# The last phase of a gated two-layer block: VectorE instead of GpSimd rounds the input tile

### What is the reference?

```python
def fp4_quant_dequant(x):                      # blocks of 16 along the last dim
    scale = jnp.max(jnp.abs(xb), axis=-1, keepdims=True) / 6.0
    scale = jnp.maximum(scale, jnp.float32(1e-12))
    xn = xb / scale
    idx = jnp.searchsorted(_MID, jnp.abs(xn))
    q = _GRID[idx] * jnp.sign(xn) * scale
...
gate = fp4_linear(x, w_gate)                   # x (8192, 128), w_gate, w_up (352, 128)
y = fp4_linear(x, w_up)
h = jax.nn.silu(gate) * y
return fp4_linear(h, w_down)                   # w_down (128, 352)
...
x = x + jnp.tanh(g_ffn[1]) * _L1_ffn_ref(_layernorm(x, axis=-1), ...)
```

### What does the change do?

The three rounding operations of the x tile leave the program of GpSimd. VectorE does the addition after the one for h, and the subtraction and the multiplication as its last operations of the step, behind the residual addition. The wait for the transposes of the previous pair moves along to the multiplication. The operations, their operands and the semaphores that they raise are the same.

```diff
--- before.py
+++ after.py
@@ -1663,9 +1663,6 @@
                     nc.gpsimd.tensor_tensor(rstd[:, b, :, :], var_eps[:, b, :, :],
                                             M["minus_half"][:, 0:1].unsqueeze(1).to_broadcast([P, 2, 1]),
                                             ALU.pow).then_inc(rs.sem, 1)
-                for a in x_arrays(s):
-                    pool.wait_ge(xt.sem, xt.count(s.back(1)))
-                    round_off(nc.gpsimd, pool, a)
                 for a in h_arrays(s):
                     pool.wait_ge(ht.sem, ht.count(s.back(1)))
                     pool.wait_ge(a.sem, a.count(7))
@@ -1780,12 +1777,21 @@
                 for a in h:
                     dve.wait_ge(a.sem, a.count(6))
                     v.tensor_tensor(a.r, a.t, a.c, ALU.add).then_inc(a.sem, 1)
+                for a in x:
+                    dve.wait_ge(a.sem, a.count(6))
+                    v.tensor_tensor(a.r, a.t, a.c, ALU.add).then_inc(a.end.sem, 1)
                 if lag(s, 6):
                     dve.wait_ge(down.sem, down.count(s))
                     x2 = two(s.back(6))
                     v.scalar_tensor_tensor(out=x2, in0=y_ps[:, 0:2 * P].rearrange("p (u d) -> p u d", d=D),
                                            scalar=M["tanh_g"][:, 3:4], in1=x2, op0=ALU.mult, op1=ALU.add)\
                         .then_inc(x_done.sem, 1)
+                for a in x:
+                    dve.wait_ge(a.end.sem, a.end.count(s, 1))
+                    v.tensor_tensor(a.r, a.r, a.c, ALU.subtract).then_inc(a.end.sem, 1)
+                    dve.wait_ge(a.end.sem, a.end.count(s, 2))
+                    dve.wait_ge(xt.sem, xt.count(s.back(1)))
+                    v.tensor_tensor(a.out, a.r, a.each_scale, ALU.mult).then_inc(a.end.sem, 1)
             run_steps(dve, (8, NP), LAST, body)
```

### What does the profiler show before the change?

How to read it: one execution, slowest core, us unless ns; L and a number is a source line. 1 busy time by engine, 2 the same in 40 slices (tenths; PEclk the granted TensorE clock), 3 DMA queues, 4 the chain that set the end, 5 groups by cost and what they waited for, 6 DMA issues and landing times. The chain is left out here.

```text
span 1968.1 us, 46206 instructions
## 1 busy us (share of the span) xinstructions
PE 1527.5 (78%) x11754; PEld 1026.5 (52%) x11755; DVE 1398.6 (71%) x4346; ACT 830.9 (42%) x1925; POOL 1141.8 (58%) x1327
## 2 busy tenths in 40 slices
PE   3998988998883708888997388888888788566666
PEld 1655555555552408778997144444444444355454
DVE  5687767777776118999444567767676767899997
ACT  1654544545441304445554144444444445333332
POOL 2037777777776721111111777777777773588885
PEclk9998988889995959999999588888888889799998
DMA  4411121211112664555665222222222221000000
GB/s 162 106 34 59 58 59 56 60 56 58 58 50 105 213 165 144 166 163 167 186 193 160 62 69 68 64 68 65 68 65 67 65 68 35 4 17 16 13 16 22
DMA packets 249277, 163.88 MB, mean 83 GB/s; under 512 B 95489, under 2 KB 234114, under 8 KB 248322
## 3 DMA queue, kind: packets, MB, share of 16 engines
q1 hardware_dynamic: 137714, 55.63, 10.4%
q0 software_dynamic: 28160, 57.73, 9.8%
q10 hardware_dynamic: 83344, 49.81, 8.7%
HBM read 91.75 MB, written 71.31 MB: 83 GB/s over the span
## 5 line engine op out<-in xcount | busy, mean ns | idle before, releaser
L371 POOL DMA_INDIRECT rows<-rows_out,slot x384 | 371.7, 968 | 150.0 <-issue 100.1
L356 POOL DMA_INDIRECT rows_in<-to_send,slot x324 | 317.0, 978 | 128.3 <-issue 83.3
L402 PE MATMUL score_ps<-k_sb,q_sb 128*64 128x512 f32 x1024 | 308.6, 685 | 0.0
L632 DVE SCALAR_TENSOR_TENSOR x_all<-rows,weights,x_all 128x128 f32 (+1 forms) x384 | 133.1, 347 | 157.6 <-DMA rows<-rows_out,slot 148.0
L435 PEld LDWEIGHTS pt_ps<-const_sb,probs 128*128 128x128 f32 x1024 | 113.4, 147 | 233.8 <-issue 229.6
L1215 POOL DMA_DIRECT2D xin<-rows_in x112 | 59.9, 535 | 293.7 <-issue 263.1
L810 DVE TENSOR_REDUCE neg_max<-score_ps 128x8 bf16<-128x512 f32 x256 | 171.2, 685 | 30.7 <-PE score_ps L402 30.6
L584 ACT ACTIVATE probs<-score_ps 128x512 f32<-128x512 f32 x256 | 142.7, 595 | 88.3 <-PE score_ps L412 86.6
L435 PE MATMUL pt_ps<-const_sb,probs 128*128 128x128 f32 x1024 | 177.3, 298 | 2.1 <-ACT probs_t L554 1.6
L481 PE MATMUL b_ps<-v_sb,probs_t 128*64 128x18 f32 x4096 | 161.2, 217 | 1.3 <-ACT probs_t L557 0.2
L481 PEld LDWEIGHTS b_ps<-v_sb,probs_t 128*64 128x64 f32 x4096 | 142.2, 143 | 30.1 <-issue 21.8
(11 more groups left out here) (238 smaller groups left out, 3510.3 us busy)
## 6 DMA issues: line engine op xcount, KB each, us to landing
rows_out<-yout ACTq DMA_DIRECT2D x112, 256.0 KB, 2.7
xin<-rows_in SPq DMA_DIRECT2D x336, 64.0 KB, 2.0
cx<-in_ctx SPq DMA_DIRECT2D x256, 64.0 KB, 2.0
xin<-rows_in POOLq DMA_DIRECT2D x112, 64.0 KB, 2.2
rows<-rows_out,slot POOLq DMA_INDIRECT x384
rows_in<-to_send,slot POOLq DMA_INDIRECT x324, 2.2
x_all<-in_x SPq DMA_DIRECT2D x4, 1024.0 KB, 9.9
rows_in<-zeros ACTq DMA_DIRECT2D x4, 1024.0 KB, 5.8
```

The lines of the kernel that those rows point to most:

```text
L356: pool.indirect_dma_start(M["rows_in"][:, :], bass.IndirectOffsetOnAxis(ap=slot[:, s.k % 4, j:j + 1], axis=0), to_send[:, s.k % 4, :], Non ...
L371: pool.indirect_dma_start(rows[:, s.k % 2, j, :], None, M["rows_out"][:, :], bass.IndirectOffsetOnAxis(ap=slot4[:, s.k % 4, j:j + 1], axis ...
L402: mm = pe.matmul(score_ps[64 * c:64 * c + 64, b, r, :], q_sb[:, b ^ 1, r, 64 * c:64 * c + 64], k_sb[:, b ^ 1, c, :, :], start=(layer == 1) ...
L632: v.scalar_tensor_tensor(out=xt, in0=rows[:, b, n - 1, :], scalar=at_tile(M["weights"], t)[:, n - 1:n], in1=xt, op0=ALU.mult, op1=ALU.add) ...
```

### How fast was the old version?

| | before |
|---|---|
| time, median of 3 (lowest to highest) | 1972.24 us (1971.25 to 1972.37) |
| profiled execution: own time, span | 1969.8 us, 1968.1 us |
| VectorE (DVE) busy over the span | 1398.6 us (71%) |
| GpSimd (POOL) busy over the span | 1141.8 us (58%) |
| TensorE (PE) busy over the span | 1527.5 us (78%) |
| first and last residual addition (L1786) of the last phase | 1718.0 us, 1965.4 us |
| two of them in the middle, one step apart | 1801.48 us, 1809.83 us |

### What was expected?

VectorE was taken to bound the last phase; 1.1 + 2.6 - 1.4 = 2.3 us a step over 29 steps made 65 us, some end steps paying less. Forecast 2032 us, 8 times in 10 between 1998 and 2046.

### What happened to the run time?

The kernel now needs 2.8% more time.

The changed kernel takes 2027.08 us (median of 5 runs, 2022.62 to 2028.95) against 1972.24 us: 54.8 us more, ratio 1.0276, 95% interval 1.0265 to 1.0288. It is slower. The profiled execution has a span of 2025.2 us.

The account below looks back on a forecast made before the run.

Parts of the forecast that it names:

- VectorE bounds the phase: Last phase, steady step: VectorE's instructions stand back to back over 8.35 us, while GpSimd has slack.
- Three operations more on VectorE: Input-tile rounding, last phase: three added 128x256 VectorE operations, about 0.35 us each, lengthen the step by 1.1 us.
- Old holds go: Last phase: f_var (-0.63), L1483 (-0.71) and f_shift (-0.1) no longer wait on GpSimd, -1.4 us a step.
- Two new holds: Last phase: GpSimd's L1672 holds up VectorE's new subtraction, L1674 the multiplication, about 1.3 us each, 2.6 a step.
- the case of one hold: Only one of the two blocks is met: 1.1 + 1.3 - 1.4 = 1.0 us a step, 29 us in all.
- The sum: Last phase: 1.1 + 2.6 - 1.4 = 2.3 us a step, 65 us over 29 steps with x and hidden work.
- the ends: Some steps at either end of the 29 with x and hidden work will pay less; no size given.
- The way to the other side: GpSimd's two operations run beside L1786, L1757 and the reductions unheld: step -0.3 us, kernel about 1963 us.
- The rule for which operations exclude each other: VectorE and GpSimd operations that both read two SBUF operands run one after the other; no size given.
- The rival: Last phase: VectorE is full; its added work and the add, subtract, multiply chain make the loss; no chance given.

### Why was the prediction right, and where it was off?

The main cause of the 54.8 us is that GpSimd's two roundings of the hidden tile, moved up by the change, run at the moment at which VectorE reaches its new subtraction and multiplication of the input tile, and each holds one of them up, together for 2.07 us of a step that grew from 8.36 to 10.15. The two took 1.50 and 1.49 us, and each ended 0.28 us after GpSimd's operation. With GpSimd's two operations cut to 16 values per partition and all of VectorE's instructions kept, they took 0.42 each and the kernel took 1958.4 us, 10.3 us less than the kernel before beside it. With nothing left out, but GpSimd's two operations delayed until VectorE's multiplication had ended, it took 1980.9 us, 12.2 more than before instead of 54.8.

- **VectorE bounds the phase: right.** Between 1720 and 1920 us it was busy for 200.0 of the 200 us before and for 199.3 after, and the step followed what was added to it and taken from it in every run.
- **Three operations more on VectorE, 1.1 us a step: right in size.** With GpSimd's operations small the step was 8.08 us; without the old holds the one before would have been 8.36 - 1.48 = 6.88. That leaves 1.20 us.
- **Old holds go, 1.4 us a step: right.** VectorE instructions that had waited on GpSimd's work no longer did: the scaling of the hidden tile (L1483) fell from 1.60 to 0.89 us, f_var (the variance with its epsilon, 2 values per partition) from 0.79 to 0.15, f_shift (the shift of the layer norm, 2 values) from 0.28 to 0.15; together 1.48.
- **Two new holds, 2.6 us a step: right in kind, too large.** This is the term that was mis-sized. They measured 1.08 and 1.07 us in their durations, and 2.07 in the step between the runs with long and with small GpSimd operations. The 1.3 us is what would be left of GpSimd's operation when VectorE's instruction begins; it was 1.22 and 1.21 us in the trace, as GpSimd's first one began 0.11 us ahead of the residual addition and not during it. And the sum charged the held instruction in full behind that wait, through the term of the added work. But the held instruction ended only 0.28 us after GpSimd's, where it takes 0.42 us alone, so that a hold cost about 0.14 us less than the wait. Delaying the second GpSimd operation alone gave back one hold, and the kernel came to 1995.2 us, 26.5 over the kernel before, near the 29 us at which the prediction put the case of one hold.
- **The sum, 2.3 us a step over 29 steps, 65 us: too high by the same term.** (With the rounded 2.3 it would be 66.7.) The step grew by 1.20 + 2.07 - 1.48 = 1.79 us. The three steps at the start that have no hidden work cost 1.2 us more each, which the sum left out. The forecast of 2032 us, 60 over the kernel before, took something off the 65 for the ends; but the ends took nothing off, and the holds did. Part of the nearness of 60 to the measured 54.8 is luck: holds that were put too high, ends that were put too low, and, in the profiled executions, 4.3 of 57.1 us that arose ahead of this phase in unchanged code.
- **The way to the other side**, GpSimd's operations running beside VectorE's without a hold and the step 0.3 us shorter, did not come, as the new subtraction and multiplication lay under them. With GpSimd's operations small, so that there was next to nothing to hold, the step came to 8.08 us against 8.36, the -0.3 us of that case. With GpSimd's operations whole and moved behind the multiplication, f_var was held again and the step was 8.72 us.
- **The rule for which operations exclude each other was told too narrowly.** It said that operations exclude each other when both read two SBUF operands. f_var reads one tile and a constant, and was held all the same (0.79 us against 0.15). What was not held beside a running GpSimd operation was f_hid, the product of the gated hidden tile, which reads one operand from SBUF and one from PSUM (0.87 us beside one, 0.88 without), and the reduction of the hidden tile (0.86 us both ways).

The rival was that VectorE, being full, loses by its own added work. Cutting its three operations from 256 values per partition to 16, with GpSimd's left whole, still left the kernel 33.8 us over the kernel before, and an instruction of 16 values took 1.4 us. The rival has a true part, 1.2 us a step, but the relief of 1.48 us pays for it.

TensorE's granted clock fell from 0.91 to 0.80 between 1720 and 1920 us, a mix of its two levels, 1.2 and 2.4 GHz. TensorE was busy for 136.8 of these 200 us before and 132.0 after. The clock did not set the time: VectorE was busy for 199.3 of the 200 us after, and the kernel with GpSimd's operations small was faster than the one before at a clock of 0.87.

The Trainium skill, page "SBUF — State Buffer", section "Who interferes with whom", says that VectorE and GpSimd share a pair of ports, that a VectorE instruction with two SBUF inputs contends with a GpSimd instruction that reads SBUF, and that one in a two-port performance mode, which a tensor_scalar can enter, contends with GpSimd too: who issues first has the pair for the whole instruction, and "the other **fully blocks** (not throttle)". The traces agree for two SBUF inputs: the held subtraction ended 0.28 us after GpSimd's operation with 256 values to do and 0.02 us after it with 16 (1.38 us after it had begun). The same section says that a VectorE instruction with at most one SBUF input outside those modes does not contend, and f_hid's 0.87 us beside a GpSimd operation bears that out. f_var is a tensor_scalar, but in which mode it ran no run here shows.

### What carries over to other kernels?

Before work is moved between VectorE and GpSimd, write down for each engine when its long operations that read SBUF will run after the move, not only how long they are. Taking work off an engine that is not the bottleneck moves its other work earlier, and here that put two long operations right under the bottleneck engine's new two-operand instructions: they began 0.15 us after VectorE's addition for the hidden tile had ended, and not 2.05 us after it. Where such operations must overlap, a wait that puts GpSimd's beside VectorE's reductions and PSUM reads can cost VectorE little. Here it gave back 42.6 of the 54.8 us, but the moved work did not pay even then: the kernel stayed 12.2 us slower than the one before.

### What did the runs show of the hardware that was not expected?

- A hold costs about what is left of the other engine's operation, however small the held one is: with the three added operations cut to 16 values, f_shift, 2 values per partition, took 1.27 us against 0.15 and ended 0.02 us after GpSimd's. An instruction of 256 values lost 1.08 us to a rest of 1.22.
- Who starts first is not held, even when it is by 10 ns. With the added operations small, the multiplication started at 1817.65 us and GpSimd's operation at 1817.66; the multiplication took 0.17 us and the hold went to the next instruction. It was so in each of the 26 steps with an f_shift from 1720 us on, the start 10 to 20 ns ahead each time.
- GpSimd's operations are stretched too. Its power of 2 values took 1.60 us at the median in the kernel before, when VectorE's scalings and mask operations ran one after the other beside it, and 0.69 us in the changed kernel. That those held it up is read from the overlap alone; no run tested it.
